# A graph network on one core: node stage ahead of the count, gathers in eight slots, a new step for the first loop

## What was changed

- The first node stage moves ahead of the count, in PE's and DVE's programs. At its end DVE writes the indices of eight groups at once.
- Gathers have V = 8 slots: `gat`'s four and the four of `rows`, which is idle in the first loop.
- The count's `hot` has four buffers.
- The limits are counted in 8 steps on 128 partitions instead of 32 on 32: each quarter of the partitions takes eight limits, and the product with ones adds the quarters.
- The destination scores are kept as three bf16 numbers whose sum is the fp32 value (`split_scores`, three small DVE instructions per tile); `by_node` writes bf16 for the first loop, and three bf16 products per block of edges replace one of fp32.
- The first loop's step: PE does `turn_keys`, `sum_messages`, then `find_places`; keys are laid out contiguously, are turned by bf16 transposes into bf16, the old x1 is added by DVE (`add_sums`) and not by PE; `pick` and `add_sums` stand at the end of DVE's step.
- Second loop: `turn_edges` runs one group ahead of the products, turned attributes have two buffers. SP loads the edges of the first four groups ahead of the second node stage, and in every pass, at its end, those of the first four groups again.
- Eight buffers of sums instead of four in the third loop.
- Rows of `parts` have 257 numbers instead of 264; the clearing of the padding goes.

```diff
+V = 8
-YW = 2 * F + 8
+YW = 2 * F + 1
...
-        score_dst = dram("score_dst", [N + P, HEADS])
+        score_dst = dram("score_dst", [N + P, 3 * HEADS], BF16)
...
-        hot = sb("hot", [P, 2, 4, B, J], BF16)
-        hot_t = sb("hot_t", [P, J, P], BF16)
+        hot = sb("hot", [P, U, 4 * B * J], BF16)
+        hot_t = sb("hot_t", [P, 2, J, P], BF16)
...
-        sums = [xn[:, k, 0, :] for k in range(4)]
+        def fetched(v):
+
+            return gat[:, v, :] if v < U else rows[:, v - U].rearrange("p j f -> p (j f)")[:, 0:J * TW]
+
+        sums = [xn[:, k % XU, k // XU, :] for k in range(V)]
...
 # SP
-            nodes(1)
+            for s in range(U):
+                load_edges(s, s, GE)
+            nodes(1)
...
+                for s in range(U):
+                    sp.wait_ge(z1_up, 4 * (U * (w * GU + GU) + s + 1))
+                    sp.sem_inc(past_waits, 1)
+                    load_edges(s, s, GE)
                 sp.sem_inc(pass_done[1], 1)
...
+            for s in range(U):
+                sp.wait_ge(ea_in[s], 32 * (passes * GU + 1))
...
 # POOL
-                    pool.wait_ge(node_out, t + 2)
+                    pool.wait_ge(scores_up, t + 1)
...
-                with pool.Fori(0, GU) as i:
-                    for s in range(U):
-                        pool.wait_ge(slot_up, w * GC + U * i + s + 1)
+                with pool.Fori(0, GV) as i:
+                    for s in range(V):
+                        pool.wait_ge(slot_up, w * G + V * i + s + 1)
                         pool.sem_inc(past_waits, 1)
                         for j in range(J):
                             nc.gpsimd.indirect_dma_start(
-                                out=gat[:, s, j * TW:(j + 1) * TW], out_offset=None, in_=table0,
+                                out=fetched(s)[:, j * TW:(j + 1) * TW], out_offset=None, in_=table0,
...
 # PE
-                    twice = hot[:, s % 2, :, :, j].rearrange("p d b -> p (d b)")
-                    pe.matmul(ps[:, 2 + j // 4, (j % 4) * P:(j % 4 + 1) * P], twice, ident_b[:],
-                              start=True, stop=True).then_inc(turned_ps, 1)
+                    twice = hot_j[:, s, j].rearrange("p r b -> p (r b)")
+                    pe.transpose(turned_b[:, j, :], twice, ident_b[:]).then_inc(turned_ps, 1)
                     mmi = pe.matmul(ps[:, 7, j * B:J * B], twice,
-                                    hot[:, s % 2, 2, :, j].unsqueeze(1).to_broadcast([P, J - j, B]),
+                                    hot_j[:, s, j, 2, :].unsqueeze(1).to_broadcast([P, J - j, B]),
...
                     pe.wait_ge(digits_up, q)
-                    pe.wait_ge(picked_up, q + 1 if s == 1 and first else q)
-                    if s > 1 or not first:
-                        find_places((s - 2) % U, q - 2)
                     turn_keys((s - 1) % U, q - 1)
                     sum_messages((s - 1) % U, q - 1)
+                    if s > 1 or not first:
+                        pe.wait_ge(picked_up, q)
+                        find_places((s - 2) % U, q - 2)
...
-                    mmi = pe.matmul(ps[:, 6, j * HEADS:(j + 1) * HEADS],
-                                    to_edge[:, 0, j * P:(j + 1) * P], sdw[:, s, :], start=True, stop=True)
+                    for k in range(3):
+                        mmi = pe.matmul(ps[:, 4, SCORES + j * HEADS:SCORES + (j + 1) * HEADS], to_edge_b[:, j * P:(j + 1) * P],
+                                        sdw[:, s, k * HEADS:(k + 1) * HEADS], start=(k == 0), stop=(k == 2))
...
-                pe.wait_ge(x1_in, 16 * (q + 1))
-                pe.matmul(out_ps, ident[:], x1w[:], start=False, stop=True).then_inc(acc_up, 1)
...
 # ACT
-                        act.wait_ge(acc_up, q + 1)
-                        nc.scalar.activation(x1o[:], ps[:, 4, 0:F], ACT.Copy).then_inc(copied0, 1)
-                        act.wait_ge(copied0, q + 3)
-                        act.dma_start(x1[bass.ds(first, P), :], x1o[:]).then_inc(x1_st, 16)
                         for h in range(2):
                             act.wait_ge(equal_ps, 2 * q + h + 1)
...
+                        act.wait_ge(copied0, q + 3)
+                        act.dma_start(x1[bass.ds(first, P), :], x1o[:]).then_inc(x1_st, 16)
...
 # DVE
+            def split_scores(t, s):
+
+                rest = sd_rest[0:PN, s]
+                dve.wait_ge(node_out, t + 2)
+                nc.vector.tensor_tensor(rest, rest, sd0[0:PN, s, :, 0, :], ALU.subtract).then_inc(scores_dve, 1)
+                dve.wait_ge(scores_dve, 2 * t + 1)
+                nc.vector.tensor_copy(sd0[0:PN, s, :, 1, :], rest).then_inc(scores_dve, 1)
+                dve.wait_ge(scores_dve, 2 * t + 2)
+                nc.vector.tensor_tensor(sd0[0:PN, s, :, 2, :], rest, sd0[0:PN, s, :, 1, :],
+                                        ALU.subtract).then_inc(scores_up, 1)
...
+            nodes(0)
+            for s in range(V):
+                next_gather(s, s)
...
-            link(nc.vector.memset(counted[:], 0.0))
-            for b in range(B):
-                link(nc.vector.scalar_tensor_tensor(counted[:, (b + 1) % 2, :], place[0:B, :], total[0:B, 3, b:b + 1],
-                                                    counted[:, b % 2, :], ALU.is_ge, ALU.add))
+            part = B // 4
...
+            for b in range(1, part):
+                link(nc.vector.scalar_tensor_tensor(counted[:, b % 2, :], place[:], ends_of[:, b:b + 1],
+                                                    counted[:, (b - 1) % 2, :], ALU.is_ge, ALU.add))
...
+            def add_sums(q):
+                dve.wait_ge(acc_up, q + 1)
+                dve.wait_ge(x1_in, 16 * (q + 1))
+                nc.vector.tensor_tensor(x1o[:], ps[:, 4, 0:F], x1w[:], ALU.add).then_inc(copied0, 1)
...
                 by_edge(s, iota_ps).then_inc(to_node0, 1)
+                if last:
+                    dve.wait_ge(expanded, U + q + 1)
+                if v > 1 or not first:
+                    dve.wait_ge(places_ps, q - 1)
+                    pick((s - 2) % U, q - 2, g - 2)
+                if last:
+                    add_sums(q - 1)
```

More of the change, by code:

```diff
@@ L1158, in node_outs, with step @@
                                             ALU.add).then_inc(b_second, 1)
+            def split_scores(t, s):
[7 more added lines that the diff above has]
+                                        ALU.subtract).then_inc(scores_up, 1)
             def nodes(layer):
-                def step(i, s, last=False):
+                def step(i, s, last=False, first=False):
                     if not last:
                         normalise(layer, XU * i + s + 2, (i + 1) if s >= XU - 2 else i, (s + 2) % XU)
+                    if layer == 0 and not first:
+                        split_scores(XU * i + s - 1, (s - 1) % XU)
                     if layer == 1:
@@ L1168, in nodes @@
                 normalise(layer, 1, 0, 1)
-                with dve.Fori(0, T // XU - 1) as i:
+                for s in range(XU):
+                    step(0, s, first=s == 0)
+                with dve.Fori(0, T // XU - 2) as i:
                     for s in range(XU):
-                        step(i, s)
+                        step(i + 1, s)
                 for s in range(XU):
                     step(T // XU - 1, s, last=s == XU - 1)
+                if layer == 0:
+                    split_scores(T - 2, (T - 2) % XU)
+                    split_scores(T - 1, (T - 1) % XU)
                 if layer == 1:
@@ new lines, in one_hot_once @@
+            def one_hot_once(s, g):
+                return nc.vector.tensor_tensor(
+                    hot_r[:, s, 0:4:2], iota_b[:, 0:2], key[:, bass.ds(g, 1), :, :].rearrange(
+                        "p g d j -> p (g d) j").unsqueeze(2).to_broadcast([P, 2, B, J]), ALU.is_equal)
+            dve.sem_inc(hist_ps, U)
+            with dve.Fori(0, GU) as i:
+                for s in range(U):
+                    dve.wait_ge(hist_ps, U * i + s + 1)
+                    one_hot_once(s, U * i + s).then_inc(hist_hot, 1)
@@ new lines, in _ @@
+            for h in range(2):
+                link(nc.vector.tensor_scalar(same[:, h, :], iota_m[:].rearrange("p r n -> p (r n)"), digit[:, h:h + 1],
+                                             None, ALU.is_equal))
+            link(nc.vector.tensor_scalar(iota_u, iota_u, digit[:, 2:3], None, ALU.is_equal))
+            dve.wait_ge(hist_ps, G + U + 1)
+            link(nc.vector.tensor_tensor(
+                masked, ps[:, 0, :].rearrange("p (h b u) -> p h b u", h=2, b=B),
+                iota_u.rearrange("p (b u) -> p b u", b=B).unsqueeze(1).to_broadcast([P, 2, B, J]), ALU.mult))
@@ new lines, in _ @@
+            part = B // 4
+            for r in range(4):
+                ins = nc.vector.tensor_copy(ends_of[r * B:(r + 1) * B, :],
+                                            total[r * B:(r + 1) * B, 3, r * part:(r + 1) * part])
+                ins.then_inc(prep_dve, 1)
+            step[0] += 4
+            dve.wait_ge(prep_dve, step[0])
```

(6 more changed lines are left out.)

405 lines of the change are left out of this document (211 added, 194 removed).

## The computation

```
h = relu(layernorm(x)); t = h @ W.T                        # 4 heads of 32
att[e] = leaky_relu(a_src . t[src[e]] + a_dst . t[dst[e]])  # per head
x = x + segment_sum(att[e] * t[src[e]], dst)
h = relu(layernorm(x))
z[e] = concat(h[src[e]], h[dst[e]], edge_attr[e])           # 384 numbers
x = x + segment_sum(relu(z @ W_weight + b_w) * sigmoid(z @ W_gate + b_g), src)
```

## Baseline

| | |
|---|---|
| median of 3 runs | 5865.9 us (5855.31 to 5866.43) |
| profiled execution | 5868.12 us, its span 5866.5 us |
| busy: PE, DVE, ACT, POOL | 81%, 58%, 30%, 62% of the span |
| granted TensorE clock, mean | 0.912 |
| DMA | 849 MB, 145 GB/s |

### One profiled run, no edit

One profiled execution on the slowest core, in us unless ns is written; L12 is line 12 of the kernel. 1 busy time (PEld: TensorE's weight loads), 2 busy tenths in 40 slices (PEclk: granted clock), 3 DMA queues, 4 the chain that ended last, 5 costly groups with the idle time before them and its releaser, 6 DMA issues.

```text
span 5866.5 us, 125850 instructions
## 1 busy us (share of the span) xinstructions
PE 4757.8 (81%) x36031; PEld 3901.3 (67%) x36031; DVE 3391.2 (58%) x7758; ACT 1769.1 (30%) x3582; POOL 3661.0 (62%) x3930
## 2 busy tenths in 40 slices
PE   6488888988888888889888888888888857777773
PEld 2377777777777777658777777777777745555552
DVE  7777777777777777752222222222222269888885
ACT  0222222222222222333222322223222334444442
POOL 1277777777777777347777777777777733333332
PEclk8788888888888888899999999999999989999997
DMA  1333223222222222365555555555555478888887
GB/s 36 128 70 71 69 70 69 70 69 69 68 69 69 69 68 68 107 225 177 170 169 168 167 170 170 168 168 168 171 168 167 152 236 265 249 250 243 249 249 230
DMA packets 442315, 849.11 MB, mean 145 GB/s; under 512 B 121444, under 2 KB 262202, under 8 KB 442287
## 3 DMA queue, kind: packets, MB, share of 16 engines
q1 hardware_dynamic: 200623, 422.52, 24.3%
q0 software_dynamic: 179312, 392.12, 23.5%
q10 hardware_dynamic: 62352, 34.15, 1.9%
HBM read 542.52 MB, written 305.89 MB: 145 GB/s over the span
## 4 chain that ended last, share of the span: by engine, by line
PE 32%; DMA 26%; POOL 16%; issue 13%; ACT 5%; DVE 4%; POOLq 2%; ACTq 1%; DVEq 0%; SPq 0%
POOL parts L551 16%; DMA x<-xn 11%; DMA parts<-rows,sidx 8%; PE ps L704 7%; PE ps L693 7%; PE ps L731 5%; DMA late<-xn 3%; ACT earlier L924 3%; PE ps L691 3%; ACT rows L941 2%; DMA x1w<-x 2%; PE ps L669 2%; PE ps L683 1%; PE ps L707 1%; PE ps L715 1%
## 5 line engine op out<-in xcount | busy, mean ns | idle before, releaser
L551 POOL DMA_INDIRECT parts<-rows,sidx x1664 | 1636.9, 984 | 525.3 <-issue 444.3
L533 POOL DMA_INDIRECT gat<-table,sidx x1664 | 1584.2, 952 | 535.5 <-issue 510.1
L784 PE MATMUL ps<-w_edge,eat 128*128 128x256 f32 x3328 | 1003.7, 383 | 0.0
L786 PE MATMUL ps<-nodes_w,to_edge 128*128 128x256 f32 x3328 | 991.2, 379 | 0.0
L1321 DVE COPY rows<-srcf 128x8 f32 x208 | 45.2, 217 | 1513.4 <-DMA parts<-rows,sidx 1513.3
L941 ACT ACTIVATE rows<-ps 128x512 f32<-128x512 f32 x832 | 434.7, 602 | 1473.0 <-DMA parts<-rows,sidx 1393.8
L786 PEld LDWEIGHTS ps<-nodes_w,to_edge 128*128 128x128 f32 x3328 | 633.2, 190 | 86.3
L784 PEld LDWEIGHTS ps<-w_edge,eat 128*128 128x128 f32 x3328 | 617.1, 190 | 77.3
L1195 DVE TENSOR_SCALAR to_edge<-ps,iota_p 128x1024 f32<-128x1024 f32 x417 | 535.4, 1284 | 86.2 <-PE ps L669 73.7
L704 PE MATMUL ps<-msg,to_node 128*128 128x128 f32 x3328 | 577.1, 344 | 2.7 <-DVE msg L1244 2.7
L693 PE MATMUL ps<-hot 128*128 128x256 bf16 (+7 forms) x1664 | 571.8, 431 | 0.0
(11 more groups left out here) (201 smaller groups left out, 7259.3 us busy)
## 6 DMA issues: line engine op xcount, KB each, us to landing
rows<-parts SPq DMA_DIRECT2D x208, 1056.0 KB, 5.8
ea<-in_edge_attr SPq DMA_DIRECT2D x414, 256.0 KB
gat<-table,sidx POOLq DMA_INDIRECT x1664
nodes_w<-table_b SPq DMA_DIRECT2D x208, 128.0 KB
parts<-rows,sidx POOLq DMA_INDIRECT x1664
nodes_w<-table_a SPq DMA_DIRECT2D x416, 64.0 KB, 4.2
x1w<-x ACTq DMA_DIRECT2D x208, 64.0 KB
x<-x1o ACTq DMA_DIRECT2D x208, 64.0 KB
```

The costliest lines, as they stand in the source:

```text
L533: nc.gpsimd.indirect_dma_start(out=gat[:, s, j * TW:(j + 1) * TW], out_offset=None, in_=table0, in_offset=bass.IndirectOffsetOnAxis(ap=sid ...
L551: nc.gpsimd.indirect_dma_start(out=parts, out_offset=bass.IndirectOffsetOnAxis(ap=sidx[:, s, j:j + 1], axis=0), in_=rows[:, s, j, :], in_o ...
L784: pe.matmul(z, eat[:, j // 4, (j % 4) * P:(j % 4 + 1) * P], w_edge[:], start=True, stop=False)
L786: mmi = pe.matmul(z, to_edge[:, s % 2, j * P:(j + 1) * P], nodes_w[:, s, :], start=False, stop=True)
```

## A guess before measuring

PE and POOL were taken as two chains of nearly equal length in the first loop, POOL's in full in the second, landings in the third; -134 + 7 - 5 - 7 - 3 = -142 gave 5724 us, range 5645 to 5805.

## Timing with the edit

The edit saved 3.1% of the run time.

The changed kernel takes **5677.5 us** (median of 4 runs, 5664.2 to 5683.8) against 5860.6 for the kernel before (4 runs on the same chip): ratio 0.9685, 95% interval 0.9656 to 0.9715. Forecast were 5724 us, range 5645 to 5805. The profiled execution of after has a span of 5682.1 us, 184.4 less than before, where the sum in the prediction gave 142.

The account below looks back on a forecast made before the run.

Parts of the forecast that it names:

- What sets the first loop: First loop: POOL's gathers set 10.10 us per step, and PE's gain of 4 us becomes idle time.
- When POOL starts: First loop: gathers from 155, first messages at 276, last messages at 2300 against 2433.7, so -134 us.
- 208 x 0.43 = 90 us: Count: with four buffers DVE's wait for PE goes and the count takes 90 us, to 243.
- +7: Second node stage: eight edge loads, 2 MB, ahead of its first x1 load cost 7 us, bounds 0 and +12.
- -5: Second loop's start: the wait of 5.52 us for the first turned edges goes, 5 us less.
- -7: Third loop's end: with eight buffers four more POOL steps fall where no rows are loaded, 7 us less.
- -3: Rows of 257 numbers: 2.65% fewer bytes, at most 28 us in the third loop, taken as 3 us less.
- Rival 1: Count and gathers exclude each other: the count grows by 61 us, total 5785; chance 0.07.
- Rival 2: DVE's handoffs hold the first loop at 10.31 us per step, -24 instead of -134, total 5834; chance 0.06.
- rival 3: Third loop: eight buffers do feed POOL, 0.32 us per step goes, -66 more, total 5658; chance 0.09.
- Rival 4: First loop: PE falls to its slow clock, step 10.5 or 12.3 us, total 6182 at 12.3; chance 0.06.
- Rival 5: Third loop: rows no longer beginning on 32 bytes cost half more, +218 us, total 5942; chance 0.04.

Follow-up runs that it names:

- edges_behind: The changed kernel with the first four groups of edge rows loaded behind the second node stage instead of ahead of it: 5664.5 us.
- changed_again: The changed kernel once more, unedited, as the measure for the runs beside it: 5666.6 us.
- rows264: The changed kernel with rows of 264 numbers again instead of 257, eight buffers of sums and all else kept: 5666.2 us.

## Afterwards

### Why the prediction was right, and where its terms were off

**What sets the first loop.** Right. POOL's gathers stand 1.253 us apart, 10.02 per step (forecast 10.10), and neither 1.5 nor 1.6 us more work on PE per step moves that, while two gathers less move it to DVE's 8.1. PE's step came to 6.35 us (forecast 6.3), the messages 2.99, turn_keys 0.95, the scores 0.62.

**When POOL starts.** The shape was right, its size too small: last messages at 2257 instead of 2300. First gather 153.1 (155). The largest error is the term "208 x 0.43 = 90 us" for the count. It took 70.6 us, since 0.86 for a pair is two instructions with a wait behind them, and in an unbroken row they overlap to 0.346 each, 0.339 over the whole count. That is 19 us of the 43. The node stage ended 4 us earlier, the stretch from the counted end to the first messages took 7.1 us instead of 12, and 200 steps at 10.02 instead of 10.10 give 16. The four together make 44. The end of the count took 21.6 (20.9).

**What each part is worth**, by the runs: the new order of node stage and count 73 us, four more slots 40, two more buffers in the count 47 (the old clock of that stage included), the limits 17. These are not additive: with the count first there is no pause for more slots to fill. PE's shorter step is needed for the pace alone, from 10.31 to 10.02, some 60 us over 207 steps; that the 10.31 were PE's own 10.33 is the reading that the prediction gave. The 9 steps with a wait for a gather before, against 174 after, bear it out, but no run set PE back to it.

**Second node stage and second loop.** +7 and -5 forecast; 9 and 7.6 in the rows of `edges_behind`, and 154.8 us from the last messages to the first scatter against 153.4 before. The second loop's scatters span 2142.7 us against 2142.6.

**Third loop.** The profile gave 1035.2 us against 1044.4, -9, and the forecast -7 and -3. That agreement is luck: four buffers alone don't bring 7 us back, 264 numbers don't bring 3. What the prediction said of the loop's end is in the rows all the same. There POOL's steps are 3.1 to 3.2 us apart, 8 of them before (5777.26 to 5802.96) and with four buffers (5565.10 to 5590.59), 12 with eight (5580.41 to 5618.38). But ahead of it the steps take 5.11, 4.94 and 5.11 us in these three profiles and 5.02 in `changed_again`, and this spread is larger than the 7 us. The adds wait for landings in all of these kernels (414.5 us of 900 in one line). The means do say that the changed kernels are a little quicker here, 1027.1 us over ten profiles against one of 1044.4, but the same ten reach 1044.0. Whether the two parts do something only together was not tried, and stays open.

**The rivals.** Rival 1 (count and gathers exclude each other) fell: with 52 gathers beside it the count's instructions start 0.333 us apart in its middle, as with none. The gathers themselves took 1.03 to 1.04 us there instead of 0.95, in a stretch that ends in a pause anyway. The Trainium skill (SBUF — State Buffer, "SBUF: two separate sides") has a DVE instruction with two SBUF inputs and a GpSimd one that reads SBUF lock each other out for a whole instruction; for this DVE instruction (two bf16 inputs) and an indirect DMA the trace shows no more than those 0.09 us. Rival 2 fell by the pace, rival 3 by four buffers doing as well. Rival 4 was half seen: the granted clock of PE is 0.85 while it idles a third of the loop, and its sums take 2.99 us at a granted 0.60, but they had cost 3.03 before as well, at 0.67, and 3.4 us of slack cover all of it. Rival 5 fell: the rows land in 5.7 us instead of 5.8, and 264 numbers give the same time. By the Trainium skill (DMA: Bandwidth & Descriptors, "How a descriptor splits into AXI transactions") rows off a 256-byte boundary would take back a part of the 2.65% saved. The trace agrees as far as it goes: for each MB that it moves in 825 us of the third loop, the queue of the row loads takes 0.370% of that time on 16 engines with 264 numbers (`rows264`, and before), and 0.371 to 0.375% in seven profiles with 257. In the time neither the saving nor the loss can be seen.

### What to carry to other kernels

Where one engine issues without a pause to the end of a loop, ask only two things of a change: when that engine starts for good, and its pace; 595 us less work on the busiest engine bought hardly 60 us of pace, and the earlier start and the fuller slots came through whole. Slots are worth their count times the step if the consumer is late at the start, and nothing if it isn't. Where an engine waits for its own transfers to land before it may issue the next, look for a further place to put them before you add buffers in front of it: four more buffers gave nothing, and one more table 74 us, although each transfer then took longer.

### What the runs showed that I had not expected

- DVE instructions in an unbroken row run closer than their records: 0.427 us by the median, 0.339 from start to start. Estimates from a row with waits in it come out too long, here by a fifth.
- The granted clock changes within one stage and within one step: 1.00 in the middle of the count with four buffers, 0.73 with two; and in the first loop 0.60 in the burst of the sums, 1.00 with twice the products, so that 32 took 3.64 us where 16 had taken 2.99. A mean over a loop (0.84 and 0.95 there) hides this, and PE's busy share alone doesn't tell it.
- Operands read with a stride of 8 bf16 elements cost PE 421 ns on the mean of L719 against 226. In L718, where only one of the two operands is strided, it is 239 against 219.
- A third target for the adding DMAs lengthened each of them by a quarter, from 4.0 to 5.0 us or more, and the loop still gained 78 us.
